# Window attention in eight- and four-way array tiles, with q and P stored whole

### Which function is being tuned?

```
for i in range(6):                      # DEPTH
    q, k, v = split(shift(x) @ Wqkv[i]) # 16 heads of 64
    q, k = l2norm(q) * qs, l2norm(k) * ks, then rotated
    # per window of 32 queries: the window's own 32 keys and the 32 before
    sim  = einsum('bhwie,bhwje->bhwij', q_window, k_two_windows) * 8
    attn = softmax(where(mask, -max, sim))
    out  = einsum('bhwij,bhwje->bhwie', attn, v_two_windows)
    x = out @ Wo[i] + x
    x = (a * gelu(gate)) @ W2[i] + b2[i] + x   # of norm(shift(x)) @ W1[i] + b1[i]
```

### Which lines change?

The scores of a block become one call of 64 matmuls. Each takes one head in 64 rows and its 32 queries of one window as 32 columns of weights, and streams 64 keys; the even head of a pair uses the upper 64 rows and writes to bank PS[0], the odd head the lower rows and PS[1]. P V becomes one call of 64 matmuls, each 64 rows by 64 columns of weights with 32 streamed columns; keys of the two halves of the block's windows lie in the upper and lower rows and write to PO[0] and PO[1]. The buffers qTz and PTz, 128 x 8 x 4 x 2 x 32 and 128 x 8 x 2 x 2 x 2 x 32, give way to double-buffered ones without zeros, into which q and P are each copied by two full-height copies per block instead of four of half height. The order of calls in pair(k) is set anew on all four engines (that of TensorE is shown), and the waits follow the new counts.

```diff
-        qTz = sb("qTz", [P, NP, 4, 2, WIN])
+        qT = sb("qT", [P, 2, NP, P])
...
-        PTz = sb("PTz", [P, NP, 2, 2, 2, WIN])
+        PTu = sb("PTu", [P, 2, 2, 4, P])
...
-                    sp.wait_ge(pv_mm, 2 * s - 2)
+                    sp.wait_ge(pv_mm, s - 1)
...
-            pool.memset(qTz[:, :, :, :, :], 0.0).then_inc(zeroed, 1)
...
-            def scores(s, h):
+            def scores(s):
 
                 if not is_block(s):
                     return
-                pe.wait_ge(qk_copied, 4 * s + 3 + h)
-                take(PS[h], ps_shifted, 2 * s + h + 1)
-                for p in range(4):
+                pe.wait_ge(qk_copied, 4 * s + 4)
+                take(PS[0], ps_shifted, 2 * s + 1)
+                take(PS[1], ps_shifted, 2 * s + 2)
+                for c in range(4):
                     for u in range(2):
                         for i in range(2):
-                            w = 2 * u + i
-                            lo = WIN * w
-                            mm = pe.matmul(PS[h][HALF * i:HALF * i + HALF, P * p + HALF * u:P * p + HALF * u + HALF],
-                                           qTz[:, 4 * h + p, w, :, :].rearrange("p a t -> p (a t)"),
-                                           kT[:, 4 * h + p, s % NK, lo:lo + 2 * WIN], start=True, stop=True)
+                            for b in range(2):
+                                for a in range(2):
+                                    r, w, lo = slice(HALF * a, HALF * a + HALF), 2 * u + i, HALF * i + WIN * b
+                                    mm = pe.matmul(PS[a][lo:lo + WIN, P * c + HALF * u:P * c + HALF * u + HALF],
+                                                   qT[r, s % 2, 2 * c + b, WIN * w:WIN * w + WIN],
+                                                   kT[r, 2 * c + b, s % NK, WIN * w:WIN * w + 2 * WIN], start=True, stop=True)
                 mm.then_inc(scored, 1)
...
-            def pv(s, h):
+            def pv(s):
 
                 if not is_block(s):
                     return
-                pe.wait_ge(p_copied, 2 * s + h + 1)
+                pe.wait_ge(p_copied, 2 * s + 2)
                 pe.wait_ge(v_copied, 2 * s + 2)
                 pe.wait_ge(vs_in[s % 2], 32 * (s // 2 + 1))
-                take(PO[h], ot_copied, 2 * s + h + 1)
-                for p in range(4):
+                take(PO[0], ot_copied, 2 * s + 1)
+                take(PO[1], ot_copied, 2 * s + 2)
+                for c in range(NP):
                     for i in range(2):
                         for a in range(2):
-                            head = 2 * (4 * h + p) + a
-                            v = V[:, s % NV, head, :] if i else VS[:, s % 2, head, :]
-                            out = PO[h][HALF * a:HALF * a + HALF, P * p:P * p + P].rearrange("p (u i t) -> p i u t", u=2, i=2)
-                            mm = pe.matmul(out[:, i], v, PTz[:, 4 * h + p, i, a, :, :].rearrange("p u t -> p (u t)"),
-                                           start=True, stop=True)
+                            for u in range(2):
+                                r = slice(HALF * u, HALF * u + HALF)
+                                v = V[r, s % NV, 2 * c + a, :] if i else VS[r, s % 2, 2 * c + a, :]
+                                lo = HALF * c + WIN * i
+                                mm = pe.matmul(PO[u][HALF * a:HALF * a + HALF, lo:lo + WIN], v,
+                                               PTu[r, s % 2, a, c // 2, HALF * i + WIN * (c % 2):HALF * i + WIN * (c % 2) + WIN], start=True, stop=True)
                 mm.then_inc(pv_mm, 1)
...
-                scores(2 * k - 4, 1)
+                v_proj(2 * k - 3, 0)
+                scores(2 * k - 4)
+                qk_proj(2 * k - 2, 0)
+                turn_p(2 * k - 5, 0)
                 v_proj(2 * k - 3, 1)
-                qk_proj(2 * k - 2, 0)
+                turn_p(2 * k - 5, 1)
                 out_proj(2 * k - 6)
-                turn_p(2 * k - 5, 1)
                 qk_proj(2 * k - 2, 1)
+                ff_back(k - 4)
                 turn_qk(2 * k - 3, 0)
-                ff_back(k - 4)
-                pv(2 * k - 5, 0)
+                turn_qk(2 * k - 3, 1)
                 ff_up(k - 4, 0)
                 qk_proj(2 * k - 2, 2)
-                pv(2 * k - 5, 1)
-                turn_qk(2 * k - 3, 1)
+                pv(2 * k - 5)
+                qk_proj(2 * k - 2, 3)
+                turn_qk(2 * k - 3, 2)
                 ff_up(k - 4, 1)
-                qk_proj(2 * k - 2, 3)
                 ff_up(k - 4, 2)
+                v_proj(2 * k - 2, 0)
                 out_proj(2 * k - 5)
-                turn_qk(2 * k - 3, 2)
                 ff_down(k - 4)
-                v_proj(2 * k - 2, 0)
-                scores(2 * k - 3, 0)
                 turn_qk(2 * k - 3, 3)
                 qk_proj(2 * k - 1, 0)
                 v_proj(2 * k - 2, 1)
+                scores(2 * k - 3)
+                qk_proj(2 * k - 1, 1)
+                qk_proj(2 * k - 1, 2)
                 turn_p(2 * k - 4, 0)
-                scores(2 * k - 3, 1)
-                qk_proj(2 * k - 1, 1)
                 turn_p(2 * k - 4, 1)
-                qk_proj(2 * k - 1, 2)
                 turn_qk(2 * k - 2, 0)
-                pv(2 * k - 4, 0)
                 turn_qk(2 * k - 2, 1)
-                ff_turn(k - 3)
                 qk_proj(2 * k - 1, 3)
                 turn_qk(2 * k - 2, 2)
-                pv(2 * k - 4, 1)
+                ff_turn(k - 3)
+                pv(2 * k - 4)
                 turn_qk(2 * k - 2, 3)
-                v_proj(2 * k - 1, 0)
-                turn_p(2 * k - 3, 0)
-                scores(2 * k - 2, 0)
...
                 act.wait_ge(qk_turned, 4 * s + h + 1)
+                if s >= 2:
+                    act.wait_ge(scored, s - 1)
+                act.copy(qT[:, s % 2, 4 * h:4 * h + 4, :].rearrange("p c t -> p (c t)"), PT[h][:, :]).then_inc(qk_copied, 1)
+
+            def copy_k(s, h):
+
+                if not is_block(s):
+                    return
+                act.wait_ge(qk_turned, 4 * s + h + 3)
                 if s == 0:
-                    act.wait_ge(zeroed, 8)
-                if s > 0:
-                    act.wait_ge(scored, 2 * s - 1 + h)
-                for a in range(2):
-                    r = slice(HALF * a, HALF * a + HALF)
-                    ins = act.copy(qTz[r, 4 * h:4 * h + 4, :, a, :].rearrange("p c w t -> p (c w) t"),
-                                   PT[h][r, :].rearrange("p (c t) -> p c t", t=WIN))
-                ins.then_inc(qk_copied, 1)
-
-            def copy_k(s, h):
-
-                if not is_block(s):
-                    return
-                act.wait_ge(qk_turned, 4 * s + h + 3)
+                    act.wait_ge(zeroed, 6)
                 if s >= 3:
 
-                    act.wait_ge(scored, 2 * s - 5 + h)
+                    act.wait_ge(scored, s - 2)
...
                 act.wait_ge(p_turned, 2 * s + h + 1)
-                if s > 0:
-                    act.wait_ge(pv_mm, 2 * s - 1 + h)
-                for u in range(2):
-                    r = slice(HALF * u, HALF * u + HALF)
-                    ins = act.copy(PTz[r, 4 * h:4 * h + 4, :, :, u, :].rearrange("p c i a t -> p (c i a) t"),
-                                   PT[h][r, :].rearrange("p (c t) -> p c t", t=WIN))
-                ins.then_inc(p_copied, 1)
-
-            def copy_ot(s, h):
+                if s >= 2:
+                    act.wait_ge(pv_mm, s - 1)
+                act.copy(PTu[:, s % 2, h, :, :].rearrange("p c t -> p (c t)"), PT[h][:, :]).then_inc(p_copied, 1)
+
+            def copy_ot(s, u):
 
                 if not is_block(s):
                     return
-                act.wait_ge(pv_mm, 2 * s + h + 1)
+                act.wait_ge(pv_mm, s + 1)
                 if s > 0:
                     act.wait_ge(wo_mm, s)
-                act.copy(OT[:, 4 * h:4 * h + 4, :], PO[h][:, :].rearrange("p (c t) -> p c t", t=P)).then_inc(ot_copied, 1)
+                act.copy(OT[:, :, HALF * u:HALF * u + HALF], PO[u][:, :].rearrange("p (c t) -> p c t", t=HALF)).then_inc(ot_copied, 1)
...
-                dve.wait_ge(scored, 2 * s + h + 1)
+                dve.wait_ge(scored, s + 1)
...
-            dve.memset(PTz[:, :, :, :, :, :], 0.0).then_inc(zeroed, 1)
...
```

More of the change, by code:

```diff
@@ L1021, in stage_b @@
         FF_LOADS = 2 + 3 * len(FK) + 3
-        PAIRS = range(-8, S // 2 + 11)
+        PAIRS = range(-8, S // 2 + 12)
         is_block = lambda s: 0 <= s < S
@@ L1068, in _ @@
             front.load(sp, 0)
-            sp.wait_ge(zeroed, 8)
+            sp.wait_ge(zeroed, 6)
             for s in range(S):
@@ L1159, in pair @@
             def pair(k):
+                add(2 * k - 9, 0)
+                norm(2 * k - 10, 3)
+                add(2 * k - 9, 1)
+                x_low(k - 4)
+                scale_table(2 * k - 7)
+                p_norm(2 * k - 11, 0)
+                add(2 * k - 9, 2)
+                p_norm(2 * k - 11, 1)
+                norm(2 * k - 9, 0)
```

(173 more changed lines are left out.)

### What does the profiler show before the change?

One profiled execution on the slowest core, in us unless ns is written; L12 is line 12 of the kernel. 1 busy time (PEld: TensorE's weight loads), 2 busy tenths in 40 slices (PEclk: granted clock), 3 DMA queues, 4 the chain that ended last, 5 costly groups with the idle time before them and its releaser, 6 DMA issues. The chain is left out here.

```text
span 1127.0 us, 28260 instructions; the slowest of 8 cores (1112.5 to 1127.0 us)
## 1 busy us (share of the span) xinstructions
PE 900.2 (80%) x10175; PEld 760.3 (67%) x10175; DVE 970.4 (86%) x2323; ACT 824.0 (73%) x1716; POOL 785.9 (70%) x763
## 2 busy tenths in 40 slices
PE   3242000289999999999999999999999999966596
PEld 2232000158888888888888888888888888754496
DVE  8988999489999999999999999999999999547634
ACT  4343122369999999999999999999999999744243
POOL 3975545389988888888988888888988887302200
PEclk8556555579999999999999999999999999977699
DMA  2001000341111112121311122021211011014000
GB/s 78 0 1 28 5 5 6 113 103 54 53 38 54 55 53 63 49 58 54 91 54 38 54 79 58 28 58 54 77 39 39 21 40 40 20 27 145 1 1 10
DMA packets 43757, 51.84 MB, mean 46 GB/s; under 512 B 17318, under 2 KB 32228, under 8 KB 43620
## 3 DMA queue, kind: packets, MB, share of 16 engines
q1 hardware_dynamic: 43620, 50.04, 15.9%
HBM read 24.07 MB, written 0.79 MB: 22 GB/s over the span
## 5 line engine op out<-in xcount | busy, mean ns | idle before, releaser
L1121 POOL TENSOR_TENSOR b_qk<-b_qk,b_m 128x512 f32<-128x512 f32 x192 | 247.0, 1287 | 24.3 <-DVE b_m L1652 23.8
L1130 POOL TENSOR_TENSOR b_qk<-b_qk,b_rn 128x512 f32<-128x512 f32 x192 | 199.1, 1049 | 62.8 <-DVE b_rn L1694 62.8
L1649 DVE TENSOR_TENSOR b_qk<-b_PQ,b_tab 128x512 f32<-128x512 f32 x192 | 130.3, 679 | 25.8 <-ACT b_sq L1416 24.5
L1652 DVE TENSOR_TENSOR b_m<-b_PQ,b_tab 128x512 f32<-128x512 f32 x192 | 130.5, 680 | 0.1
L1660 DVE TENSOR_REDUCE b_ss<-b_sq 128x8 f32<-128x512 f32 x192 | 125.7, 675 | 0.9 <-ACT b_sq L1416 0.9
L1416 ACT ACTIVATE b_sq<-b_PQ 128x512 f32<-128x512 f32 x192 | 114.4, 597 | 12.9 <-PE b_PQ L1220 8.7
L1246 PE MATMUL b_PT<-zero_ident,b_qk 128*128 128x128 f32 x768 | 121.4, 281 | 0.9 <-POOL b_qk L1130 0.9
L1156 POOL TENSOR_TENSOR b_Sm<-b_Sm,b_rinv 128x512 f32<-128x512 f32 x96 | 100.4, 1046 | 20.4 <-DVE b_rinv L1741 20.4
L1519 ACT COPY b_PTz<-b_PT 64x512 f32<-64x512 f32 x192 | 111.0, 578 | 4.8 <-PE b_PT L1272 2.8
L1438 ACT COPY b_qTz<-b_PT 64x512 f32<-64x512 f32 x192 | 110.6, 576 | 2.0 <-PE b_PT L1246 0.3
L1260 PEld LDWEIGHTS b_PS<-b_kT,b_qTz 128*64 128x64 f32 x3072 | 96.2, 139 | 18.0 <-issue 16.4
(11 more groups left out here) (328 smaller groups left out, 2434.1 us busy)
## 6 DMA issues: line engine op xcount, KB each, us to landing
b_VS<-b_V SPq DMA_DIRECT2D x48, 384.0 KB, 3.5
raw<-in_L_ffn_Wqkv_dram SPq DMA_DIRECT2D x24, 384.0 KB, 5.1
b_VS<-b_V SPq DMA_DIRECT2D x48, 128.0 KB, 3.6
b_wo<-in_L_ffn_Wo_dram SPq DMA_DIRECT2D x6, 512.0 KB
d_w<-in_L_ffn_W_dram SPq DMA_DIRECT2D x2, 1024.0 KB, 9.7
b_w<-in_L_ffn_W_dram SPq DMA_DIRECT2D x6, 341.0 KB
a_X<-in_L_attn_x_dram SPq DMA_DIRECT2D x2, 512.0 KB, 5.4
b_rot<-in_rot_dram SPq DMA_DIRECT2D x1, 768.0 KB, 7.5
```

Source lines behind the costliest of these rows:

```text
L1121: pool.tensor_tensor(x, x, m2[:, c % 2, :], ALU.add).then_inc(summed, 1)
L1130: pool.tensor_tensor(x, x, rn[:, s % 2, 8 * c:8 * c + 8].unsqueeze(2).broadcast_to([P, 8, DH]), ALU.mult)\
L1649: dve.tensor_tensor(qk[:, s % 2, c * 512:(c + 1) * 512].rearrange("p (h d) -> p h d", d=DH), src, ctab, ALU.mult)
L1652: dve.tensor_tensor(m2[:, c % 2, :].rearrange("p (h a d) -> p h a d", a=2, d=DH // 2), swapped, stab, ALU.mult)\
```

### What were the times without the change?

| | before |
|---|---|
| time, median of three | 1126.92 us |
| profiled execution | 1128.81 us |
| its span (slowest core) | 1127.0 us |
| spans of the 8 cores | 1112.5 to 1127.0 us |
| TensorE busy (weight loads) | 900.2 us, 80% (760.3 us) |
| VectorE busy | 970.4 us, 86% |
| ScalarE busy | 824.0 us, 73% |
| GpSimd busy | 785.9 us, 70% |
| mean granted TensorE clock of the slowest core | 0.884 |

### Did it help?

The kernel now needs 3.5% more time.

The changed kernel takes 1167.67 us, median of four runs (1166.48 to 1168.94), against 1128.76 us before, timed beside it: 1.0346 times as long, 95% interval 1.0307 to 1.0386. The profiled execution's slowest core has a span of 1165.5 us; the other cores lie between 1139.9 and 1164.6 us.

The account below looks back on a forecast made before the run. TensorE set the pace at 15.4 us per block; relieved, it leaves VectorE (14.54 us of work) as limit at about 15.0 us. Saving 0.4 us over 48 blocks, about 20 us, gave 1106 us, range 1084 to 1134 us.

Parts of the forecast that it names:

- both halve: TensorE's scores (2.19 us per block) and P V (2.26 us): columns per tile abreast halve, an estimated 2.2 us saved per block.
- half to two thirds of that saving: TensorE, scores and P V: share of 2.2 us per block kept after loads and issuing; need falls to about 14 us.
- the 20 us forecast: Window-attention walk: 0.4 us saved per block over 48 blocks, about 20 us, with 40 us as the bound.
- The other side named in the forecast: TensorE: tiles not abreast, issuing sets the pace; 4.4 us more per block, about 1335 us; slower by over 1%: 0.17.
- its milder form: TensorE: partial form of tiles not abreast and issuing setting the pace; 0.8 us more per block, 1165 us.
- ScalarE: Copies of q and P, four half-height each become two full-height: 2.2 us less per block, ScalarE from 14.4 to 12.2 us.
- VectorE as the new limit, 97% busy: Steady window-attention stretch: VectorE becomes the limit, going from 94.5% to 97% busy, a block taking about 15.0 us.

Follow-up runs that it names:

- the second kernel: Changed kernel with TensorE's scores and P V each issued in two halves, the call that follows put between the halves; 1182.03 us, ratio 1.0467.

### Why the forecast of a gain failed

The main cause: TensorE runs out of instructions in the bursts of small matmuls. In 640 us of the steady state the slowest core of the changed kernel stands still for 31.5 us without waiting for anything the profile shows (before the change: nothing), once visibly in the middle of a call, 119 of 128 matmul instructions in, while a 16 KB packet of instructions is under way. With half the instructions in each burst (every matmul of scores and P V reads all 128 rows, so that its sums mix two heads or two windows), and the order, the copies and the waits unchanged, the kernel took 1140.19 us instead of 1167.67, although its matmuls of scores and P V then needed 0.45 us more of TensorE per block. A smaller part of the loss goes with the new order of calls, as told below.

- **Where the time is.** The walk over the blocks, from the first to the last write of the attention's residual, grew from 717 us to 756 us on the slowest core, 38 us, the whole loss. The cores give the same reading by themselves: the more idle time called issue a core has between 300 and 940 us, the longer its walk. All in us, by core; the last two rows are of the kernel with half the instructions per burst:

| core | 0 | 1 | 2 | 3 | 4 | 5 | 6 | 7 |
|---|---|---|---|---|---|---|---|---|
| before: issue | 0 | 0 | 0 | 0 | 0 | 0 | 0 | 3.3 |
| before: walk | 717.5 | 717.3 | 717.3 | 717.2 | 717.3 | 717.2 | 717.3 | 720.9 |
| after: issue | 27.3 | 31.5 | 41.4 | 31.4 | 30.7 | 25.8 | 33.0 | 22.0 |
| after: walk | 749.6 | 755.8 | 768.3 | 757.9 | 747.2 | 744.4 | 758.5 | 742.1 |
| half: issue | 0 | 0 | 7.5 | 3.4 | 0 | 0.6 | 2.3 | 0 |
| half: walk | 725.0 | 723.9 | 734.9 | 727.7 | 723.6 | 725.9 | 727.6 | 723.6 |

- **Why loading can't keep up.** A packet holds 256 of TensorE's instructions: the change adds 12,288 of them and 48 packets. A call of scores uses 256 in about 1.5 us. After the change the eight cores have 244 gaps called issue in that stretch, and in the traces every one of them ends 2.2 to 3.6 us after the start of an instruction packet, while packets start 6.3 us apart in the mean. A burst that uses up a packet's worth in less time than these 2.2 us can overtake the loading. In the old form, with each matmul cut into two and 32 ns apart, as many instructions left three such gaps of thirty on the slowest core, so their number in the kernel isn't what counts. With P V in the same four tiles and at nearly the same pace, but with 128 instructions in a call (half of its products left out), one or two gaps were left before it on seven cores and none on the eighth. The Trainium skill, "Runtime: NRT & Kernel Launch", section "Instruction fetch mechanics", says that instructions are refilled in blocks of 16 KiB or 256 instructions and that crossing a boundary is mostly hidden. The packets agree (83 and 131 of 16 KB); the hiding does not, where 256 instructions last 1.63 to 2.18 us: 22 to 41 us of 640 are lost on a core.

- **The step that failed first: "both halve".** The forecast had the TensorE time of scores and P V halve by the count of streamed columns per tile abreast, and took half to two thirds of that saving of 2.2 us per block, 1.1 to 1.5 us. Measured: scores from 2.19 to 1.63 us, P V from 2.29 to 2.18 us, together 0.67 us. (The 2.26 us that the forecast had for P V before counts 13 blocks where the row holds 820 instructions, 12.8 blocks.) Streamed columns were the wrong measure. In the old form a scores instruction streaming 32 columns took 31.6 ns and one of 64 took 34.2, so what comes with each instruction sets the pace, and most likely its weight load, which no run separates from other fixed costs. The new P V streams half as much per instruction but loads the same 64 columns twice as often: 17.0 ns per instruction for twice as many. With 32 matmuls in the same four tiles, each streaming 64 columns, P V took 1.19 us per block.

- **The step that was missing: the supply of instructions.** The forecast let TensorE issue twice the matmuls without a term for getting them to it; measured, that is a mean of 30.4 us of idle time per core in 640 us. A rough estimate of the rest: the straight line through the eight cores after the change in the table above, carried to no such idle time, gives a walk of about 710 us, some 8 us less than before, so without the stalls the gain would have been well under the 20 us forecast. The other side named in the forecast was that tiles don't run abreast and issuing sets the pace, with 0.8 us per block and 1165 us as its milder form. The tiles do run abreast (12.7 ns per instruction of the scores against 34.2). That the measured time lies near 1165 us, 0.81 us per block (38.3 us over 47 steps), is luck: it came by another way. All outcomes slower by over 1% together had been given 0.17.

- **ScalarE.** The copies of q and P were forecast to give back 2.2 us per block. They did: the copies of both now take 27.1 us of 200 where they took 57.7, and ScalarE is busy for 153 us instead of 188. What this bought in time was not measured by itself. In the new order the whole copies matter: with the old zero-padded matmuls and half-height copies TensorE waited 35.4 us of 640 for the copies of P, with whole copies 12.1 to 13.6 us.

- **VectorE as the new limit, 97% busy.** Reached only without the stalls and with less TensorE work: with half the instructions and P V at 1.19 us per block (half of its products left out), VectorE was busy for 98% of the window and the kernel took 1107.52 us. In the changed kernel it was busy for 92%.

- **The order of calls was not the main cause, and it isn't free.** Its visible wait, TensorE for the copies of P (12.1 us of 640), is there at 1167.67 us and, at 13.6 us, at 1140.19 us. Moving two projections took it away, and 22.9 us of waits for VectorE came instead; the kernel took 1163.20 us. But on the four cores that had no stall with half the instructions, the walk took 723.6 to 725.0 us where it had taken 717.2 to 717.5 on seven cores before the change, although scores and P V needed 4.25 us of TensorE per block instead of 4.48. So at least 6 us of the loss go with the new order, its whole copies and its waits, which were not taken apart: the old order with the new tiles took 1306.33 us and the new order with the old matmuls and half-height copies 1196.79 us, each order with what it was not made for.

- **Another smaller part: the clock.** With the longest stalls the granted clock fell to 0.50, the lower of its two levels, for some microseconds. Core 1 stood for 3.0 us at 387 us and for 5.0 us at 777 us; stretches from their ends on, and one in between:

```profile
389.30:396.10 6.80, 6.08 (x169) 5.27 (x172) 2.85 (x10) 1.98 (x5) 2.48 (x3) 0.50 0.26 75
396.30:430.20 33.90, 30.86 (x718) 26.00 (x700) 30.45 (x68) 25.62 (x54) 27.55 (x26) 1.00 0.17 46
...
781.90:785.20 3.30, 2.82 (x11) 2.24 (x11) 0.24 (x1) 0.91 (x2) 1.38 (x3) 0.50 0.00 0
```

A stall goes with more than its own length: core 2 had 19.4 us more of them than core 7, and its walk was 26.2 us longer. How much of the 38 us the clock makes was not measured by itself.

### What carries over to other kernels?

Before cutting matmuls into smaller tiles, count instructions per microsecond of the burst, matmuls and weight loads together: here calls of 256 in 1.6 to 2.2 us outran the loading, and calls of 128 in 1.1 to 2.1 us hardly ever did. Price a small matmul by what it brings along, its weight load included, as well as by what it streams; twice the loads for half the columns each gained P V 0.11 of 2.29 us. Idle time that the profile calls issue, inside a call that has no wait, and that differs from core to core, is a sign of missing instructions; it is one when each gap ends a few us after an instruction packet started. Idle time called issue that is alike on every core was of another kind here.

### What was not expected of the hardware?

- Besides the many stalls of about 1 us there are rare long ones: 5.0 us in the changed kernel on its slowest core and 10.2 us on core 2, 5.6 and 11.2 us with the bursts in halves, 3.6 us with half the instructions and 5.9 us with P V shortened as well. They come at slower rates too. The packet that ended the 5.0 us at 777.4 us started only at 779.8 us, 14.3 us after the one before it: it was late, not slow. The DMA engines were at work in part of that stretch, in tenths of their time over 777 to 783 us; whether that delayed the packet was not tried.

```profile
DMA  1000202489999996859000000000000000000000
...
q8 instruction: 1, 0.02, 1.2%
```

- A burst of tiles has a price of its own. The same 128 matmul instructions took 1.63 us per block as one call of scores and 1.81 us as two, and P V 2.18 and 2.32 us; on a core of the second kernel whose granted clock stayed at 1.00 it was 1.79 and 2.30 us. The Trainium skill, "TensorEngine Tiling (Array Packing)", section "Key Properties", says that a change of tiling mode drains TensorE; the trace agrees in direction, by 0.12 to 0.18 us for each further burst.
